# A wide causal attention with transposes of half the rows, and a quantised convolution rebuilt around a look-ahead of two batches

### Which function is being tuned?

```python
def _L1_xattn_ref(q, k, v, w_q, w_k, w_v, w_o):          # third stage, H = 16, D_K = D_V = 64
    qh = (q @ w_q.T).reshape(b, n, H, D_K).transpose(0, 2, 1, 3)      # kh, vh likewise from the context
    scores = jnp.einsum('bhid,bhjd->bhij', qh, kh) / math.sqrt(D_K)
    scores = jnp.where(causal[None, None], scores, -jnp.inf)
    out = jnp.einsum('bhij,bhjd->bhid', jax.nn.softmax(scores, axis=-1), vh)
    return out.transpose(0, 2, 1, 3).reshape(b, n, H * D_V) @ w_o.T

def _L3_ffn_ref(x, w1, conv_w, conv_b, w2):              # eighth stage, 128 -> 512 -> 128
    def act_quant(x):                                    # per row
        scale = 127.0 / jnp.clip(jnp.max(jnp.abs(x), axis=-1, keepdims=True), 1e-05)
        return jnp.clip(jnp.round(x * scale), -128, 127) / scale
    def bit_linear(x, w):                                # weight_quant: to -1, 0, 1 times a mean
        return jnp.einsum('bsd,hd->bsh', act_quant(x), weight_quant(w))
    h = depthwise_conv1d(bit_linear(x, w1).transpose(0, 2, 1), conv_w, conv_b)   # 3 taps, padding 1
    return bit_linear(jax.nn.silu(h.transpose(0, 2, 1)), w2)

x = x + jnp.tanh(g_xattn[1]) * _L1_xattn_ref(_layernorm(x), ctx_1024, ctx_1024, ...)
...
x = x + jnp.tanh(g_ffn[3]) * _L3_ffn_ref(_layernorm(x), ...)
```

### What was edited?

In the wide attention each transpose of 128 x 128 probabilities becomes two of 64 rows, whose results lie in two banks, and the product with the values reads two 64-column pieces. The transposes of step n come right after the scores of step n + 1, before the contexts of step n - 1, and wait for both halves of the probabilities; their copies come behind the maximum of step n + 1 in the same step.

```diff
@@ attention_wide, TensorE
-    probs_t[:, n % 2, h, c * S:(c + 1) * S], start=True, stop=True)
+    probs_t[:, n % 2, :, (CH * h + c) * DKW:(CH * h + c + 1) * DKW], start=True, stop=True)
 def turn(n):
+    pe.wait_ge(s["prob_done"], 2 * n + 2)
     for h in range(2):
-        pe.wait_ge(s["prob_done"], 2 * n + h + 1)
         for c in range(CH):
-            last = nc.tensor.transpose(scores[n % 2][:, h * 512 + c * S:h * 512 + (c + 1) * S],
-                                       probs[:, n % 2, h, c * S:(c + 1) * S], st.ident[:, :])
-        last.then_inc(s["t_done"], 1)
+            for r in range(2):
+                at = r * 512 + (CH * h + c) * DKW
+                last = nc.tensor.transpose(scores[n % 2][:, at:at + DKW], probs[rows(r), n % 2, h, c * S:(c + 1) * S],
+                                           st.ident[rows(r), rows(r)])
+    last.then_inc(s["t_done"], 2)
 for n in range(-4, NO + 1):
...
     score(n + 1)
+    turn(n)
     contexts(n - 1)
...
     project_out(n - 1)
-    turn(n)
@@ attention_wide, VectorE
     todo = fills(n)
-    copy_turned(n - 1, 0)
-    copy_turned(n - 1, 1)
+    for f in todo[:1]:
+        keep(f)
     invert(n, 1)
-    for f in todo[:2]:
+    for f in todo[1:2]:
         keep(f)
...
     maximum(n + 1)
+    copy_turned(n, 0)
+    copy_turned(n, 1)
```

```diff
@@ quantised_conv
-    GROUP = 8
+    groups = [(0, 2), (2, 4)] + [(b, b + 4) for b in range(4, NB, 4)]
+    stores = [(b, b + 4) for b in range(0, NB - 4, 4)] + [(NB - 4, NB - 2), (NB - 2, NB - 1), (NB - 1, NB)]
+    # SyncE
+    for first, end in stores:
+        sp.wait_ge(x_done, end)
+        sp.dma_start(out[first:end]..., st.x[:, first * D:end * D]...).then_inc(stored, 16)
     # GpSimd: before, per group of 8: * scale, + MAGIC and max, min and - MAGIC; then * inv, batch by batch
+    rows_of(1)                              # normalise, one tensor_scalar to a batch
+    rows_of(2)
+    for k in range(1, len(groups)):
+        first, end = groups[k]
+        pool.wait_ge(amax_done, k)
+        quantise_rows(nc.gpsimd, link, first, end)   # per batch * scale + MAGIC; one max and min for the group
+        for b in range(first, end):
+            scale_back(nc.gpsimd, pool, b)           # - MAGIC, * inv; waits for xt_done of b - 2
+        if k + 2 < len(groups):
+            rows_of(k + 2)
     # TensorE
+    for b in range(-3, NB + 1):
+        if real(b + 3): turn_rows(b + 3)
+        if real(b + 2): convolve(b + 2)
+        if real(b - 1): project(b - 1)
+        if real(b): turn_hidden(b)
     # ScalarE
+    for b in range(-3, NB):
+        if real(b + 3): copy_rows(b + 3)
+        if real(b + 2): silu(b + 2)
+        if real(b + 1): to_integers(b + 1)   # h_int <- h_round - MAGIC
+        if real(b): copy_hidden(b)
     # VectorE
+    for b in range(*groups[0]):
+        last = normalise(v, b)
+    link(last)
+    link(scales(0))
+    quantise_rows(v, link, *groups[0])
+    for b in range(*groups[0]):
+        scale_back(v, dve, b)
+    scales_for_pool(1)
+    scales_for_pool(2)
+    for b in range(-1, NB + 1):
+        if real(b + 1): quantise(b + 1)      # without the step to integers
+        if real(b - 1): residual(b - 1)
+        for k in range(3, len(groups)):
+            if b == groups[k][0] - 7: scales_for_pool(k)
@@ program
-        store(nc, st, out)
+        if order[-1] != len(todo) - 1:
+            store(nc, st, out)
```

More of the change, by code:

```diff
@@ L1304, in conv_weights @@
 def conv_weights(nc, st, ctx, tot):
-    HID, TOP = 512, 127.0
+    HID = 512
     def sb(n, shape, dt=F32):
@@ L1336, in vector @@
         link(v.tensor_tensor(w_tap[:, :, :], taps[:, :, :], w1[:, :].unsqueeze(1).to_broadcast([P, 3, HID]), ALU.mult))
-        link(v.tensor_scalar(out_scale[:, :], w_mean[:, 1:2], st.tanh_g[:, 7:8], 1.0 / TOP, ALU.mult, ALU.mult))
+        link(v.tensor_scalar(out_scale[:, :], w_mean[:, 1:2], st.tanh_g[:, 7:8], None, ALU.mult))
         for k in range(3):
@@ L1519, in _, with quantised_conv @@
                 add_block(k)
-def quantised_conv(nc, st, arg):
+def quantised_conv(nc, st, arg, out):
     HID = 512
@@ L1541, in quantised_conv @@
         w_tap, w2_int, bias3, out_scale = (st.conv[n] for n in ("w_tap", "w2_int", "bias3", "out_scale"))
-        ones_b = sb("ones_b", [P, P], BF16)
         xn_all = sb("xn_all", [P, NB * D])
@@ L1547, in quantised_conv @@
         act_h = sb("act_h", [P, 2, HID])
-        hmax, hscale, hout = sb("hmax", [P, 2]), sb("hscale", [P, 2]), sb("hout", [P, 2])
+        hmax, hscale, hout = sb("hmax", [P, 2]), sb("hscale", [P, 2]), sb("hout", [P, 4])
         h_round, h_int = sb("h_round", [P, 2, HID]), sb("h_int", [P, 2, HID], BF16)
         h_int_t = sb("h_int_t", [P, 2, HID], BF16)
-        xt_ps = ps("xt_ps")
+        xt_ps = [ps("xt_ps0"), ps("xt_ps1")]
         conv = [ps("conv0"), ps("conv1")]
@@ L1554, in quantised_conv @@
         y_ps = [ps("y_ps0"), ps("y_ps1")]
[L1555 to L1558, removed]
+        (const, ln_ready, normed, amax_done, xq_done, xt_done, xqt_done, conv_done, silu_done, hround_done, hint_done, ht_done,
+         hintt_done, y_done, x_done, chain, row_chain, scaled, stored) = (
+            sem(n) for n in "const ln_ready normed amax_done xq_done xt_done xqt_done conv_done silu_done hround_done hint_done "
+            "ht_done hintt_done y_done x_done chain row_chain scaled stored".split())
@@ L1559, in quantised_conv, with real, normalise, quantise_rows @@
         ln_vector, ln_scalar = norm_scalars(nc, st, ctx, "f3")
         block = ctx.enter_context(nc.Block())
+        def real(b):
+            return 0 <= b < NB
+        def normalise(eng, b):
+            return eng.tensor_scalar(cols(xn_all, b, D), cols(st.x, b, D), cols(st.mean, b, 1), cols(st.rstd, b, 1),
+                                     ALU.subtract, ALU.mult)
+        def quantise_rows(eng, link, first, end):
+            for b in range(first, end):
+                last = eng.tensor_scalar(cols(xn_all, b, D), cols(xn_all, b, D), cols(scale, b, 1), MAGIC, ALU.mult, ALU.add)
+            link(last)
+            own = xn_all[:, first * D:end * D]
+            link(eng.tensor_scalar(own, own, MAGIC + LOW, MAGIC + TOP, ALU.max, ALU.min))
@@ new lines, in scale_back, with _ @@
+        def scale_back(eng, waiting, b):
+            wait(waiting, xt_done, b - 1)
+            eng.tensor_scalar(xq[:, b % 2, :], cols(xn_all, b, D), MAGIC, cols(inv, b, 1), ALU.subtract, ALU.mult) \
+                .then_inc(xq_done, 1)
+        @block.sync
+        def _(sp):
+            for first, end in stores:
+                sp.wait_ge(x_done, end)
+                sp.dma_start(out[first:end].rearrange("b p d -> p b d"),
+                             st.x[:, first * D:end * D].rearrange("p (b d) -> p b d", d=D)).then_inc(stored, 16)
+            sp.wait_ge(stored, 16 * len(stores))
@@ L1562, in _ @@
         @block.gpsimd
         def _(pool):
[L1564 to L1590, removed]
@@ new lines, in _, with rows_of @@
+            nc.gpsimd.memset(xq_t[:, :, :], 0.0).then_inc(const, 1)
+            link = Chain(pool, row_chain)
+            pool.wait_ge(ln_ready, 1)
+            def rows_of(k):
+                first, end = groups[k]
+                for b in range(first, end):
+                    last = normalise(nc.gpsimd, b)
+                last.then_inc(normed, 1)
+            rows_of(1)
+            rows_of(2)
+            for k in range(1, len(groups)):
+                first, end = groups[k]
+                pool.wait_ge(amax_done, k)
+                quantise_rows(nc.gpsimd, link, first, end)
+                for b in range(first, end):
+                    scale_back(nc.gpsimd, pool, b)
+                if k + 2 < len(groups):
+                    rows_of(k + 2)
@@ L1594, in _, with turn_rows, convolve, project @@
             pe.wait_ge(const, 1)
[L1596 to L1617, removed]
+            def turn_rows(b):
+                pe.wait_ge(xq_done, b + 1)
+                wait(pe, xqt_done, b - 1)
+                nc.tensor.transpose(xt_ps[b % 2][:, 0:S], xq[:, b % 2, :], st.ident[:, :]).then_inc(xt_done, 1)
+            def convolve(b):
+                pe.wait_ge(xqt_done, b + 1)
+                wait(pe, silu_done, b - 1)
+                for k in range(3):
+                    nc.tensor.matmul(conv[b % 2][:, :], xq_t[:, b % 2, k:k + S], w_tap[:, k, :], start=(k == 0), stop=False)
+                nc.tensor.matmul(conv[b % 2][:, :], st.ones_b[:, :], bias3[:, :], start=False, stop=True).then_inc(conv_done, 1)
+            def project(b):
                 pe.wait_ge(hintt_done, b + 1)
@@ L1620, in project, with turn_hidden @@
                 for c in range(HC):
-                    last = nc.tensor.matmul(y_ps[r][:, 0:D], h_int_t[:, r, c * S:(c + 1) * S], w2_int[:, c, :],
+                    last = nc.tensor.matmul(y_ps[b % 2][:, 0:D], h_int_t[:, b % 2, c * S:(c + 1) * S], w2_int[:, c, :],
                                             start=(c == 0), stop=(c == HC - 1))
```

(92 more changed lines are left out.)

### What does the profiler show before the change?

How to read it: one execution, slowest core, us unless ns; L and a number is a source line. 1 busy time by engine, 2 the same in 40 slices (tenths; PEclk the granted TensorE clock), 3 DMA queues, 4 the chain that set the end, 5 groups by cost and what they waited for, 6 DMA issues and landing times. The chain is left out here.

```text
span 1869.9 us, 45870 instructions
## 1 busy us (share of the span) xinstructions
PE 1708.4 (91%) x17153; PEld 1123.4 (60%) x17168; DVE 1122.8 (60%) x2430; ACT 857.7 (46%) x2143; POOL 615.1 (33%) x1050
## 2 busy tenths in 40 slices
PE   4999969899999999858979999979999989996897
PEld 2555554587787777656665555546777745553443
DVE  5677667566666666553276766652232256777886
ACT  3555426455555555525445344434343345443332
POOL 4466409222323223300013565400000035664350
PEclk9999959999999999959999999979999999998998
DMA  4000050000000000010010000000000010000001
GB/s 112 2 3 3 2 145 5 9 7 8 4 7 7 4 7 5 1 45 23 23 40 12 3 3 3 3 1 1 1 0 0 0 46 2 3 2 2 1 0 45
DMA packets 47715, 27.49 MB, mean 15 GB/s; under 512 B 10928, under 2 KB 44464, under 8 KB 47536
## 3 DMA queue, kind: packets, MB, share of 16 engines
q1 hardware_dynamic: 42800, 24.64, 4.7%
q10 hardware_dynamic: 4736, 0.35, 0.2%
HBM read 22.88 MB, written 2.10 MB: 13 GB/s over the span
## 5 line engine op out<-in xcount | busy, mean ns | idle before, releaser
L771 DVE TENSOR_REDUCE neg_max<-scores 128x8 f32<-128x1024 f32 x192 | 235.0, 1224 | 133.5 <-PE scores L560 48.9
L1777 POOL TENSOR_TENSOR probs<-probs,inverse 128x512 f32<-128x512 f32 x128 | 133.3, 1041 | 329.9 <-DVE inverse L1978 329.9
L528 PE MATMUL scores<-k_diag,q_all 32*128 32x512 f32 x768 | 216.0, 639 | 0.9 <-DVE dropped L2112 0.9
L542 PE MATMUL turned<-q_diag,k_all 32*128 32x512 f32 x768 | 216.4, 638 | 0.0
L706 ACT ACTIVATE probs<-turned 128x1024 f32<-128x1024 f32 x128 | 131.1, 1024 | 176.5 <-PE turned L574 176.5
L412 POOL TENSOR_TENSOR k_diag<-k_all,hmask 128x512 f32<-128x512 f32 x96 | 100.0, 1043 | 325.8 <-ACT k_all L681 290.5
L1912 ACT ACTIVATE probs<-scores,neg_max 128x128 f32<-128x128 f32 x512 | 180.7, 386 | 5.3 <-DVE neg_max L1970 5.3
L1478 ACT ACTIVATE hidden_f<-hb_f,b_f 128x512 f32<-128x512 f32 x128 | 88.0, 687 | 129.4 <-PE hb_f L1425 129.2
L1434 PEld LDWEIGHTS yb_f<-w_f,hidden_f 128*128 128x128 f32 x1024 | 119.2, 192 | 14.8 <-issue 14.8
L1434 PE MATMUL yb_f<-w_f,hidden_f 128*128 128x128 f32 x1024 | 119.3, 275 | 0.0
L1425 PE MATMUL hb_f<-xn_all_f,w_f 128*128 (+1 forms) x256 | 117.3, 602 | 0.0
(11 more groups left out here) (306 smaller groups left out, 3646.0 us busy)
## 6 DMA issues: line engine op xcount, KB each, us to landing
ctx_t<-in_ctx_t_dram SPq DMA_DIRECT2D x24, 256.0 KB, 3.2
w_f<-in_L_ffn_W_dram SPq DMA_DIRECT2D x16, 256.0 KB, 3.2
x_state<-in_x_dram SPq DMA_DIRECT2D x4, 512.0 KB, 8.4
ctx_t<-in_ctx_t_dram SPq DMA_DIRECT2D x16, 128.0 KB, 2.1
out_dram<-x_state SPq DMA_DIRECT2D x4, 512.0 KB, 5.4
w_f<-in_L_ffn_We_dram SPq DMA_DIRECT2D x1, 1024.0 KB, 6.6
taps_f<-in_L_ffn_conv_w_dram SPq DMA_DIRECT2D x1, 768.0 KB, 6.8
w_e_f<-_ffn_expert_weights_dram SPq DMA_DIRECT2D x1, 512.0 KB, 4.4
```

Of the source, the lines that this page charges most:

```text
L528: last = nc.tensor.matmul(scores[pair][:, (g % 2) * 512:(g % 2 + 1) * 512], cols(q_all, b, S)[quad_rows(g), :], k_diag[quad_rows(g), b % 2 ...
L542: nc.tensor.matmul(turned[:, (g % 2) * 512:(g % 2 + 1) * 512], cols(k_all, b, S)[quad_rows(g), :], q_diag[quad_rows(g), b % 2, :, :].rearr ...
L771: v.tensor_reduce(neg_max[:, b % 2, 8 * pair:8 * pair + 8], scores[pair][:, :].rearrange("p (h k) -> p h k", k=S), axis=X_AXIS, op=ALU.max ...
L1777: nc.gpsimd.tensor_tensor(p4, p4, inverse[:, n % 2, CH * h:CH * h + CH].unsqueeze(2).to_broadcast([P, CH, S]), ALU.mult).then_inc(s["prob_ ...
```

### What were the times without the change?

| what | value |
|---|---|
| median time of three executions | 1874.23 us |
| the profiled execution's own time | 1871.81 us |
| its span in the profile | 1869.9 us |
| mean granted TensorE clock | 0.955 |
| busy: PE, DVE, ACT, POOL | 1708.4, 1122.8, 857.7, 615.1 us |
| wide attention, score matmuls (L1825), first and last of 64 steps start at | 347.7 and 787.8 us |
| PE busy between 450 and 750 us | 300.0 of 300 us |
| in 340 to 800 us, weight loads of L1853 wait for ACT heads_t | 18.8 us, 35 times |
| in 340 to 800 us, weight loads of L1820 wait for DVE v_sb, k_t | 12.1 us, 4.6 us |
| in 1715 to 1740 us: PE busy; granted clock | 7.39 us; 0.54 |
| in 1740 to 1860 us: PE, DVE, ACT, POOL busy; granted clock | 109.54, 100.47, 41.33, 39.36 us; 0.99 |
| stores of the output at the end | 4 of 512 KB, 5.4 us from issue to landing |

### Faster or slower?

Faster: a run takes 1.8% less time than it did.

The kernel after takes 1839.79 us (median of four, 1837.54 to 1840.51) against 1872.71 us of the kernel before on the same chips: a ratio of 0.9823, 95% interval 0.9812 to 0.9835, so 1.8% faster. The profiled execution has a span of 1838.7 us where the kernel before had 1869.9 us; the mean granted clock is 0.955 in both.

A forecast was written before the change was run, and what follows sets the result against it. The prediction took TensorE to set the pace in both places, with waits at the last stage's start and end. From 1874 us it took 25 (last stage) and 10 (wide attention): 1839 us, 8 in 10 between 1815 and 1860.

The forecast's parts named there:

- The start of the last stage: Last stage: with a first group of two on VectorE, first rows reach TensorE after about 3.5 us, not 14.3; some 11 us gained.
- The stretch in the middle: Last stage, first transpose to last residual: 3.98 us a batch over 32 batches falls to about 3.6, saving some 8 us.
- with two batches of look-ahead I expect about 3.6 throughout: Last stage: a look-ahead of two batches holds TensorE at about 3.6 us a batch, besides a cold start and a tail.
- The end: Last stage, last residual to end of span, 10.4 us: most stores done by then, the last small one saves about 6.
- The wide attention: Wide attention: half transposes in pairs and fewer waits for copies bring a step from 7.0 to about 6.85 us.
- the new order closes a loop: Wide attention: transposes, contexts, ScalarE's copy, exponents, GpSimd and the next transposes form a loop of 6.6 to 7.2 us.
- the waits for VectorE's copies, about 0.3 us a step, should go: Wide attention: TensorE would no longer wait for VectorE's copies, about 0.3 us a step.
- 64 steps save 10 us: Wide attention: at about 6.85 us a step, 64 steps save 10 us in all, with an uncertainty of 20.
- the strongest way to a slower kernel: Wide attention loop: transposes still 1.04 us, query copies between exponents; step 7.5 us, 32 us lost, kernel near 1881; slower: chance 0.05.
- The sum: Whole kernel: 1874 us less 25 in the last stage and 10 in the wide attention gives 1839 us.
- the prediction had counted some 2: Last stage: GpSimd's share is some 2 us a batch and stays under 3.6.

### Why was the prediction right, and which of its steps were not?

The main cause of the measured 33 us is the last stage, which gave 30.2: 11.2 because the first rows reach TensorE sooner, 11.5 in the middle (about 6 from loops written out, about 5 from the look-ahead with the step to integers on ScalarE), and 7.5 because the state is stored while the stage runs. The wide attention gave 2.

**The start of the last stage: right.** The prediction took 3.5 us from normalising to the first transpose instead of 14.3, some 11 us gained. It became 3.2 us, 11.2 gained. With the rows put back into groups of eight the kernel took 1853.2 us, with the first transpose 14.3 us behind the norm's last small step instead of 3.6.

**The stretch in the middle: 8 us expected, 11.5 measured, and the cause was named only in part.** The step that failed is "with two batches of look-ahead I expect about 3.6 throughout". It took the pace of the loop, 3.59 us a batch, for what TensorE needs. TensorE needs 3.36. The rest was the loop itself: with nothing but the loops of the last stage written out, the kernel before took 1866.1 us instead of 1872.6, and the stretch shrank from 127.5 to 121.4 us. The look-ahead and the move of the integers to ScalarE are worth the other part: with it put back to one batch, and the integers back on VectorE, the kernel after took 1845.6 us and the stretch grew from 116.0 to 120.9 us. The profile before had the answer: its first batches, which stood outside the loop, already came 3.36 us apart (convolutions at 1742.36 and 1745.72). The Trainium skill's page "Advanced Engine Details and Errata" (Control Flow Timing) puts an unconditional branch at about 51 ns and a compare-and-branch at about 108 ns. The traces here show more for each turn of two batches, 7.15 us in the loop against 6.74 written out, so by these figures a branch alone is not all of the 0.4 us. What of it is the branch, the registers and the waits against them was not taken apart.

**The end: right, a little small.** About 6 us were expected from streamed stores, 7.5 measured. With the stores back in a block of their own the kernel took 1848.9 us, and the end was 10.5 us long again, with the same 116 us ahead of it.

**The wide attention: the loop was there and the step came out, the sum did not, and one term gave nothing.** The prediction saw that the new order closes a loop (transposes, contexts, their copy, exponents, GpSimd's product, transposes), put its length at 6.6 to 7.2 us and a step at 6.85. The step became 6.86. In the drain, where TensorE has little else to do, the loop shows bare: 6.56 us from transposes to transposes. In the middle it holds only every second step (TensorE waits for GpSimd 22 times in 45 steps, 9.7 us in all); in the others TensorE's own work is the limit. The term that gave nothing is "the waits for VectorE's copies, about 0.3 us a step, should go". These were waits of weight loads while TensorE multiplied without a gap, 310 of 310 us. They were 11.9 us (0.27 a step) between 440 and 750 us and are 12.3 after.

The term that was mis-sized is "64 steps save 10 us". Between the first and the last scores 7.9 us were gained (440.2 to 432.3), and behind them 5.5 were given back. As long as scores are left, a step of the drain takes 6.3 us in the kernel before and 6.56 in the one after; behind the last scores the old order falls to 4.77 us (contexts at 792.88 and 797.64), and the new one still takes the 6.56 of its loop once more. At the very end TensorE, which had waited 2.97 us for GpSimd, is granted 0.50 of its clock between 790 and 798 us, its lower level of 1.2 GHz, where it had 1.00 in the same place before: the last two projections take 2.08 us each instead of 1.16. Setting the last two contexts and projections to the lengths that they have at full clock gives an estimate of 3.3 us for the clock, and leaves 2.2 of the 5.5 for the new order. Why the clock fell here was not tested. Net gain 2 us instead of 10.

That the loop is real, whole transposes in the new order show: a step took 7.30 us and the kernel 1865.5 us, with TensorE's waits for GpSimd as long as with half transposes (9.5 us against 9.7), so the transposes lie inside the loop. This is what the prediction named as the strongest way to a slower kernel, at 7.5 us a step and 32 us lost; in that run the wide stage did lose 25 us against the kernel before the change. With the change as it was made it did not come about, because sixteen half transposes take 0.7 us and not 1.04. The Trainium skill's page "TensorEngine Tiling (Array Packing)" has tiles of 64 rows that can run matmuls in parallel (Tiling Modes) and different row tiles that write to different banks (Gotcha 1). By that the transposes can overlap in pairs, and the trace agrees: twice as many, each with half the columns, take two thirds of the time.

With half transposes in the old order the kernel took 1845.0 us and a step 7.02. There they stand between groups of matmuls over 128 rows, and from the projection to the next scores TensorE took 3.54 us where it had taken 3.57: 0.03 us gained by transposes that are 0.33 us shorter. In the new place, between the scores and the contexts, they add 0.49 us where the whole ones added 0.87 in the old place and add 1.03 in the new. So neither half of this edit gains a step by itself: shorter transposes in the old place gave nothing (7.02 against 6.99), and the new place with whole transposes cost 0.31. Together they save TensorE 0.38 us a step (0.87 less 0.49), of which waiting for GpSimd takes back 0.22 (9.7 us in 45 steps). That leaves about 0.16, and 0.13 were measured.

**The sum** came out at 1839 us against 1839.8 measured, and that closeness is luck: 5 us too little for the last stage and 8 us too much for the wide attention cancel in part, and the sum started from 1874 us where the kernel before took 1872.7 beside the kernel after.

### What carries over to other kernels?

Take an engine's pace from a place where nothing else is at work, here the first batches outside the loop, before calling the pace of a loop the engine's limit. When work is moved forward in a pipeline, look for the loop that this closes, sum it over all engines, and price the drain with it: there the loop stands alone. The duration of an operation is not what it costs its engine: read the time from the start of the group ahead to the start of the group behind, in the place where it will stand. Of two edits that belong together, each alone can be worth nothing or less.

### What did the runs show of the hardware?

- A loop of two batches with waits against registers cost TensorE 0.4 us a turn beside the same work written out (7.15 against 6.74 us): 6 us in the last stage of the kernel before.
- Sixteen transposes of 64 rows took TensorE 0.71 us; start to start they cost it 0.49 us between two groups of matmuls that also work on 64-row or 64-column pieces (scores and contexts), and about as much as eight whole ones (0.87 us) between groups over 128 rows.
- VectorE's rounding steps over 128x512 take 0.49 and 0.43 us alone and 1.40 and 1.14 us beside GpSimd's passes over 128x1024, and 0.62 and 0.56 us beside GpSimd's smaller steps.
- GpSimd's step with two column scalars over 128x128 (normalising) took 843 ns in the mean. All four of its steps together took 24.9 + 23.5 + 14.6 + 12.7 = 75.7 us over 30 batches, 2.5 us a batch, where the prediction had counted some 2. This stayed under the pace of 3.36 us; TensorE waited for it once, 1.0 us.
